# Two of four key rows copied by ScalarE and VectorE instead of by transfers, and query loads one step later

### What does this kernel compute?

```python
mask = adj.astype(jnp.float32) + jnp.eye(n, dtype=jnp.float32)
q = (h @ Wq.T + bq).reshape(n, N_HEADS, D_K)
k = (h @ Wk.T + bk).reshape(n, N_HEADS, D_K)
v = (h @ Wv.T + bv).reshape(n, N_HEADS, D_K)
scores = jnp.einsum('nhd,mhd->hnm', q, k) / jnp.sqrt(jnp.float32(D_K))
scores = jnp.where(mask[None, :, :] == 0, jnp.float32(-1000000000.0), scores)
attn = jax.nn.softmax(scores, axis=-1)
ctx = jnp.einsum('hnm,mhd->nhd', attn, v).reshape(n, D_MODEL)
attn_out = ctx @ Wo.T + bo
h1 = _layer_norm(h + attn_out, ln1_g, ln1_b)
ff = jax.nn.relu(h1 @ W1.T + b1) @ W2.T + b2
h2 = _layer_norm(h1 + ff, ln2_g, ln2_b)
```

### What was edited?

Rows 0 (high) and 1 (low) of each of the four `k_stack` tensors are written by ScalarE and VectorE, in four copies each of 32 partitions x 1024 for every pair, placed behind the first query item of the pair. Rows 2 and 3 are still written by transfers, 8 for each pair. TensorE waits for all three before the first scores. The loads of the query stacks stand behind the second pair's stores and no longer behind the first's.

```diff
-            DIRECT = STACK * GROUP
+
+            BY_TRANSFER = (2, 3)
+            DIRECT = len(BY_TRANSFER) * GROUP
@@ sync
                     sp.wait_ge(low_ready, key_item(i, 1) + 1)
-                    for r in range(STACK):
+                    for r in BY_TRANSFER:
                         for h in range(GROUP):
@@ sync
-                    if i == 0:
+                    if i == 1:
 
                         sp.wait_ge(halves_stored[0], 16 * len(HALF_OF))
                         for tile in range(EARLY):
@@ scalar
+                def spread_high(i):
+                    act.wait_ge(high_ready, key_item(i, 1) + 1)
+                    for h in range(GROUP):
+                        nc.scalar.activation(k_stack[h][0:DK, ds(2 * i * BANK, 2 * BANK)],
+                                             direct[h * DK:(h + 1) * DK, 0, :], ACT.Copy).then_inc(high_spread, 1)
...
                             high(half_item(i, par, o), halves[par][o][:, 0, :], (bias_k, bias_q)[w][:, f:f + 1])
+                            if par == 0 and o == 0:
+                                spread_high(i)
@@ vector
+                def spread_low(i):
+                    dve.wait_ge(low_ready, key_item(i, 1) + 1)
+                    for h in range(GROUP):
+                        nc.vector.tensor_copy(k_stack[h][DK:2 * DK, ds(2 * i * BANK, 2 * BANK)],
+                                              direct[h * DK:(h + 1) * DK, 1, :]).then_inc(low_spread, 1)
...
+                            if par == 0 and o == 0:
+                                spread_low(i)
@@ tensor
-                        pe.wait_ge(direct_stored, 16 * STACK * GROUP * BLOCKS // 2)
+                        pe.wait_ge(direct_stored, 16 * 2 * GROUP * BLOCKS // 2)
+                        pe.wait_ge(high_spread, GROUP * BLOCKS // 2)
+                        pe.wait_ge(low_spread, GROUP * BLOCKS // 2)
```

More of the change, by code:

```diff
@@ L104, in build_gnn_layer @@
         direct_stored = sem("direct_stored")
+        high_spread = sem("high_spread")
+        low_spread = sem("low_spread")
         v_stored = sem("v_stored")
```

### What did one profiled run look like?

How to read it: one execution, slowest core, us unless ns; L and a number is a source line. 1 busy time by engine, 2 the same in 40 slices (tenths; PEclk the granted TensorE clock), 3 DMA queues, 4 the chain that set the end, 5 groups by cost and what they waited for, 6 DMA issues and landing times. The chain is left out here.

```text
span 2349.2 us, 50985 instructions
## 1 busy us (share of the span) xinstructions
PE 2293.8 (98%) x20224; PEld 1791.9 (76%) x20224; DVE 1815.7 (77%) x3636; ACT 1898.0 (81%) x2708; POOL 1069.9 (46%) x728
## 2 busy tenths in 40 slices
PE   8799999999999999999899999999999999989997
PEld 4478888888888888888788888888888888756665
DVE  3388888888888888888788888888888888645454
ACT  2189999999999999999899999999999999922221
POOL 5265555555555555543755555555555553000000
PEclk9889999999999999999999999999999999999999
DMA  9932332233333333347432232232322231301110
GB/s 262 317 89 83 87 85 80 81 85 86 86 87 86 87 87 86 87 112 186 119 90 84 81 87 85 84 87 77 87 85 86 77 88 48 93 21 54 54 36 18
DMA packets 163163, 217.24 MB, mean 92 GB/s; under 512 B 18512, under 2 KB 86864, under 8 KB 162416
## 3 DMA queue, kind: packets, MB, share of 16 engines
q1 hardware_dynamic: 161584, 209.66, 31.6%
q0 software_dynamic: 1344, 4.33, 0.6%
HBM read 182.46 MB, written 23.07 MB: 87 GB/s over the span
## 5 line engine op out<-in xcount | busy, mean ns | idle before, releaser
L691 DVE CUSTOM_DVE_ANT_0 exps<-score_ps,mask 128x1024 f32<-128x1024 f32 x1024 | 1227.7, 1218 | 55.4 <-PE score_ps L551 9.2
L131 POOL TENSOR_SCALAR mask<-adj_part 128x512 bf16<-128x512 int32 x512 | 980.1, 1923 | 273.0 <-DMA adj_part<-in_adj 259.6
L663 ACT ACTIVATE exps<-exps,neg_max 128x2048 f32<-128x2048 f32 x512 | 1021.7, 1998 | 21.3 <-DVE neg_max L702 21.3
L575 PE MATMUL turn_ps<-ident,exps 128*128 128x128 f32 x8192 | 1002.2, 275 | 3.8 <-ACT exps L663 2.3
L575 PEld LDWEIGHTS turn_ps<-ident,exps 128*128 128x128 f32 x8192 | 922.6, 142 | 81.3 <-ACT exps L663 4.1
L650 ACT ACTIVATE turned_sb<-turn_ps 128x512 f32<-128x512 f32 x1536 | 822.6, 598 | 122.3 <-PE turn_ps L575 122.3
L551 PE MATMUL score_ps<-k_stack,q_stack 128*128 128x512 f32 x2048 | 642.9, 426 | 14.6 <-DVE part_max L691 7.6
L595 PE MATMUL ctx_ps<-turned_sb,v_sb 128*32 128x256 f32 x8192 | 468.6, 381 | 0.0
L551 PEld LDWEIGHTS score_ps<-k_stack,q_stack 128*128 128x128 f32 x2048 | 339.4, 191 | 106.1 <-issue 58.8
L595 PEld LDWEIGHTS ctx_ps<-turned_sb,v_sb 128*32 128x32 f32 x8192 | 253.1, 110 | 200.4 <-issue 46.2
L716 DVE COPY turned_sb<-turn_ps 128x512 f32<-128x512 f32 x512 | 353.2, 690 | 40.6 <-PE turn_ps L575 12.0
(11 more groups left out here) (56 smaller groups left out, 593.0 us busy)
## 6 DMA issues: line engine op xcount, KB each, us to landing
adj_part<-in_adj SPq DMA_DIRECT2D x496, 256.0 KB, 2.8
q_stack<-q_halves SPq DMA_DIRECT2D x256, 64.0 KB, 2.3
k_stack<-direct SPq DMA_DIRECT2D x64, 128.0 KB, 6.6
q_halves<-halves SPq DMA_DIRECT2D x16, 512.0 KB, 9.0
k_stack<-k_halves SPq DMA_DIRECT2D x16, 512.0 KB, 12.9
x_cols<-in_x_T SPq DMA_DIRECT2D x8, 512.0 KB, 8.8
adj_part<-in_adj POOLq DMA_DIRECT2D x16, 256.0 KB, 6.1
k_halves<-halves SPq DMA_DIRECT2D x8, 512.0 KB, 9.8
```

The source lines that it names most:

```text
L131: nc.gpsimd.tensor_scalar(mask[buf][:, c * CONV:(c + 1) * CONV], adj_part[c % 2][:, :], 0.0, MASKED, ALU.is_equal, ALU.mult).then_inc(adj_ ...
L575: last = nc.tensor.transpose(turn_ps[n % TURN_BANKS][:, j * P:(j + 1) * P], part[:, kt * P:(kt + 1) * P], ident[:, :])
L663: nc.scalar.activation(exps[s][:, cols], exps[s][:, cols], ACT.Exp, bias=neg_max[:, b, s:s + 1], scale=1.0, accum_out=half_sums[:, b, half ...
L691: nc.vector.tensor_tensor_reduce(out=exps[s][:, part_of(u, k)], in0=score_ps[s][:, :], in1=mask[u // GROUP % 2 * PAIRED + s][:, k * WIDE:( ...
```

### What were the times without the change?

| what | us |
|---|---|
| time before, median of 3 | 2358.11 (2355.88 to 2359.44) |
| the profiled execution: its time | 2350.95 |
| the profiled execution: its span | 2349.2 |
| TensorE busy | 2293.8 (98%) |
| ScalarE busy | 1898.0 (81%) |
| VectorE busy | 1815.7 (77%) |
| GpSimd busy | 1069.9 (46%) |
| transfers of `direct` into `k_stack`: 64 of 128 KB, median from issue to landing | 6.6 each |

### Faster or slower?

The kernel now needs 0.85% less time.

The changed kernel took 2336.18 us (median of four runs, 2335.68 to 2338.69) against 2358.04 us for the kernel before (2355.88 to 2359.44): 21.9 us less, ratio 0.9915 with a 95% interval of 0.9903 to 0.9927. The profiled execution took 2335.68 us, with a span of 2333.9 us.

A forecast was written before the change was run, and what follows sets the result against it. The prediction took the DMA transfers to bound the first stage: 8.4 us of TensorE's waits plus about 5 at the barrier, 13.4, less some 3 for moved query loads, about 10 us off 2358, gave 2348 us, range 2342 to 2355.

The forecast's parts named there:

- the cause that was named first: In the first stage, the transfers bind; 32 fewer of them take 4.2 MB, or 13.7 us, off the DMA engines.
- The sum: First stage: 13.4 us of TensorE's waits less some 3 us for moved loads, about 10 us, reaching the end whole.
- The transfers bind, not an engine.: First stage, 60 to 105 us: all 16 DMA engines are full, share 1.05 and 1.06, at 305 to 321 GB/s.
- The 5.7 us of issues saved for each pair: SyncE's queue, first stage: half of its issues for the key transfers go, about 5.7 us for each pair.
- TensorE's two waits, 8.4 us, and 5 of 7 us at the barrier.: First stage: TensorE's waits for `direct`, 6.08 and 2.31 us, and about 5 of 7 us at the barrier could go.
- Less some 3 us of the moved query loads.: SyncE's queue, first stage: 16 query-load issues ahead of the third pair's key transfers leave some wait for `direct`, perhaps 3 us.
- The base: Whole kernel: the time before, 2358 us, from which the forecast took 10 us to reach 2348 us.
- The way to slower: First stage: slower copies hold up evictions, TensorE stalls some 4 us per pair, end near 2363 us; slower had chance 0.04.

### Why was the prediction wrong?

The forecast was 2348 us (2342 to 2355); the kernel took 2336.18 us. The direction and the place were right: only the first stage was meant to change, and the gain made there reached the end but for 1.1 us. The size was half of what came, and the cause that was named first was the smaller one.

**The main cause.** The change took 32 issues off SyncE's queue, which set the end of the first stage: with only the issues put back, 13.7 of the 21.9 us went. In the kernel before that queue issued, behind the first projections, all transfers of the stage but GpSimd's loads of `adj`. Its 64 key transfers, those from the buffer `direct` into `k_stack`, held it for 10.13 + 10.30 + 11.89 + 11.50 = 43.8 us of the 95.5 us from 16.7 to 112.2 us, when its last store was issued and the barrier could open. The first three of these rows:

```profile
16.74 10.13 SPq L249 DMA_DIRECT2D k_stack<-direct  x16
...
47.60 10.30 SPq L249 DMA_DIRECT2D k_stack<-direct  x16
...
70.03 11.89 SPq L249 DMA_DIRECT2D k_stack<-direct  x16
```

In the changed kernel 32 of them hold it for 5.03 + 5.50 + 5.42 + 6.79 = 22.7 us. That is 21.1 us of issuing taken off a queue that stood waiting for only 9.3 of those 95.5 us; its last store came 112.22 - 95.70 = 16.5 us earlier, and not 21.1, as the queue now waits 25.6 us for the engines. With the changed kernel's transfers cut in two, so that the number of issues was back and not one byte more moved, the time was 2349.85 us: 13.7 of the 21.9 us were lost again, and TensorE waited 10.79 us at the barrier for a queue that had waited 2.3 us in 93. With the bytes put back in four large extra transfers, it was 2344.56 us: 8.4 us lost, some of it by the four issues themselves. So the issues are the larger share and the DMA load the smaller. The two were tried one at a time; that they add up so nearly to the whole isn't proof that they are independent, and they aren't quite, because the load also makes single issues longer (last section). No run issued part of the transfers from a second queue.

**The sum: this is the step that failed.** It took 8.4 us of TensorE's waits and 5 of the barrier's, less 3 us for the moved query loads, and came to about 10. Three of its terms were wrong: the 3 us were nothing, TensorE's clock, worth most of 2.9 us, was put at nothing, and the base was the median time while the waits came from a shorter execution, which is worth 6.6 us. With them it is 10.4 + 3 + 2.9 + 0.1 of rounding, 16.4 us at the first scores; less 1.1 us in the later stages it is 15.3 us between the two profiled spans, and 21.9 us with the 6.6. The parts that follow take them one by one.

**"The transfers bind, not an engine."** Half right. I read a DMA share of 1.05 as the limit and priced the bytes that went at 13.7 us; put back, they cost 8.4. The 5.7 us of issues saved for each pair were named and not pursued. The sum goes by TensorE's waits, though, and would have been the same with the right cause. That the two numbers for the waits and the bytes, 13.4 and 13.7, agreed was luck and bore nothing out; it would be luck too if four times 5.7, 23 us, were held for the 21.9 that came, as the queue's last store moved by 16.5 us. The share of 1.05 didn't show that the stage could go no faster: the changed kernel has 1.02 from 60 to 90 us, with TensorE working all the time. The Trainium skill ("DMA: Bandwidth & Descriptors", "Issuing engines are not separate DMA queues") says that spreading DMAs over engines saves only the sequencer's time to start them, "which is usually small relative to the DMA itself". The trace agrees for a single transfer: one of 128 KB (131,072 bytes) held the queue for 0.63 us and took 5.6 us to land (median, changed kernel). But 305 GB/s move its bytes in 0.43 us, so a row of such transfers took the queue longer to issue than the DMA engines at that rate to move.

**"TensorE's two waits, 8.4 us, and 5 of 7 us at the barrier."** Right: both waits of 6.08 and 2.31 us are gone, and the barrier's went from 6.99 to 1.88 us.

**"Less some 3 us of the moved query loads."** Wrong. ScalarE did wait 6.66 us for `direct` in the last pair, but TensorE ran on without a gap. With the copies but the query loads in their old place the kernel took 2337.13 us, a ratio to before of 0.9917 beside the change's 0.9915; with the query loads moved alone, a ratio of 0.9998. The move costs nothing and by itself brings nothing that these runs can measure.

**The clock, left out.** TensorE's projections ended at 105.82 us before and at 94.52 us after, 11.3 us apart, of which the two waits are 8.39. Most of the other 2.9 us is the clock: from 60 to 80 us the kernel before was granted 0.83, and the first four matmuls behind the wait of 6.08 us took 3.78 us, against 1.98 us for the four behind the shorter one. The changed kernel has 1.00 there. The windows, before and then after:

```profile
60.00:80.00 20.00, 13.92 (x38) 7.99 (x38) 6.49 (x12) 5.17 (x8) 11.32 (x8) 0.83 1.06 339
```

```profile
60.00:80.00 20.00, 20.00 (x64) 11.91 (x63) 11.64 (x20) 7.87 (x11) 11.86 (x9) 1.00 0.99 272
```

The profiles then add up: 8.39 + 2.9 + 5.11 = 16.4 us at the first scores. Of the 1.1 us given back later, one wait of TensorE in the attention stage accounts for more than the whole: 7.88 us in the changed kernel and 6.33 before.

**The base.** I took the waits from an execution of 2350.95 us and took their sum off a median of 2358 us. Two more profiles of the kernel before, on another chip, had their first scores at 115.51 and 115.78 us instead of 112.81, with the same 2236.3 to 2236.6 us behind them: TensorE's waits from 20 us to the first scores, the barrier's included, were 17.5 and 18.1 us in them instead of 15.4. This shows about 3 of the 6.6 us between the 21.9 us timed and the 15.3 us profiled. Where the other 3.6 us lie stays open. They needn't lie in the first stage: the kernel before with nothing but its query loads moved, profiled at 2360.20 us, had 2240.8 us behind its first scores, as its one long wait in the attention stage was 9.91 us instead of 6.33.

**The way to slower.** The prediction feared that the copies would hold TensorE up by some 4 us in each pair and put the end near 2363 us; four such stalls would be 16 us and end near 2374, so that number doesn't follow. None of it came: the copies took 1.05 and 0.69 us each, and TensorE worked without a gap.

**Why not more.** From 11.75 to 94.52 us TensorE now works without a pause, and the barrier costs 1.88 us: the stage has gone over from SyncE's queue to TensorE.

### What carries over to other kernels?

Where one queue issues nearly all transfers of a stage, add up its issue times and its waits and compare them with the stage's length, before and apart from the share of the DMA engines; both can be full at once, and here putting back either the issues or the bytes lost a part of the gain. Ask whose last instruction opens the barrier: here it was the queue, so issues that went counted even where no engine waited for that transfer, until the queue had to wait for the engines itself. And take the base time from the execution that the waits are read from; where the timed runs spread over 7 us, one profile can miss a third of the gain.

### What did the runs show of the hardware that was not expected?

- A DMA share of 1 is no fixed rate. From 20 to 105 us the kernel before showed 1.03 at 294 GB/s, and the kernel with the extra 1 MB transfers 1.04 at 317 GB/s.
- In the first pair an issue from SyncE took about the same for half the bytes: 16 transfers of 64 KB took 10.17 us, 0.64 us each, and 8 of 128 KB 5.03 us, 0.63 us each. Halving a transfer doubled its price in the queue for each byte.
- An issue isn't always that short. In the last pair the 8 of 128 KB took 6.79 us, 0.85 us each, and 8.24 us with the extra transfers. Two x loads of 512 KB held the queue for 0.95 us in the changed kernel and for 3.67 us with the query loads in their old place. So the load of the DMA engines also reaches the queue; what holds such an issue no run here separates.
- A copy of 32 partitions x 1024 took 1.05 us on ScalarE and 0.69 us on VectorE, to the same or to other partitions, where the same move by a transfer took 5.6 us from issue to landing (median in the changed kernel) and 0.63 us of the queue.
